# Two copies of ScalarE change places in the dispatch loops of a two-layer gated block

### What does this kernel compute?

```python
# layer 0: TOPK = 2, inner width 128            layer 1: K = 4, inner width 176
logits = xt @ Wr.T + bias
topk_val, topk_idx = jax.lax.top_k(softmax(logits), TOPK)
w = topk_val / (jnp.sum(topk_val, axis=-1, keepdims=True) + EPS)
g = jnp.einsum('th,ehi->tei', xt, Wg)
u = jnp.einsum('th,ehi->tei', xt, Wu)
y = jnp.einsum('tei,eih->teh', silu(g) * u, Wd)
routed = jnp.einsum('tke,tk,teh->th', one_hot(topk_idx, E), w, y)
x = x + jnp.tanh(g_ffn) * (routed + shared)
```

### What does the change do?

In ScalarE's two calls of `pairs`, `turned_high` (lag 2) goes ahead of `rows_out` (lag 3).

```diff
-            pairs(0, (0, rows_high), (1, rows_silu), (3, rows_out), (2, turned_high), (0, qkv_high))
+            pairs(0, (0, rows_high), (1, rows_silu), (2, turned_high), (3, rows_out), (0, qkv_high))
...
-            pairs(1, (0, rows_high), (1, rows_silu), (3, rows_out), (2, turned_high))
+            pairs(1, (0, rows_high), (1, rows_silu), (2, turned_high), (3, rows_out))
```

### What does the profiler show before the change?

One profiled execution on the slowest core, in us unless ns is written; L12 is line 12 of the kernel. 1 busy time (PEld: TensorE's weight loads), 2 busy tenths in 40 slices (PEclk: granted clock), 3 DMA queues, 4 the chain that ended last, 5 costly groups with the idle time before them and its releaser, 6 DMA issues.

```text
span 772.1 us, 13342 instructions
## 1 busy us (share of the span) xinstructions
PE 592.8 (77%) x3494; PEld 496.5 (64%) x3494; DVE 490.1 (63%) x1663; ACT 316.5 (41%) x724; POOL 313.3 (41%) x377
## 2 busy tenths in 40 slices
PE   3868998876398885169877389999689999999800
PEld 2435554555287774148766367888579999999700
DVE  4569777675354542797767678776745565555448
ACT  2657755332044552035433055444335445545400
POOL 3325336444324556452135677700004444444410
PEclk9889998668589998569996579999879999999955
DMA  7673001011356542630003246622214444444277
GB/s 250 216 241 102 1 2 43 28 43 57 98 159 187 149 145 89 226 115 1 1 28 118 74 133 199 204 86 62 83 49 133 134 127 131 139 131 129 84 283 281
DMA packets 57638, 91.97 MB, mean 119 GB/s; under 512 B 9184, under 2 KB 39840, under 8 KB 57568
## 3 DMA queue, kind: packets, MB, share of 16 engines
q1 hardware_dynamic: 46816, 61.35, 25.9%
q0 software_dynamic: 10752, 29.77, 10.6%
HBM read 54.90 MB, written 36.18 MB: 118 GB/s over the span
## 4 chain that ended last, share of the span: by engine, by line
PE 47%; DVE 20%; issue 11%; POOL 8%; DMA 7%; ACT 4%; SPq 3%; POOLq 0%; DVEq 0%; ACTq 0%
DVE x L1310 5%; PE gu_bank L1416 5%; PE pair_bank L1416 5%; PE gu_bank L1418 4%; PE gu_bank L1417 4%; PE pair_bank L1417 4%; PE pair_bank L1418 4%; PE bank L1678 3%; PE bank L1416 3%; PE bank L1417 3%; PE bank L1418 3%; DMA xs<-x_rows 3%; POOL rstd L555 3%; POOL x_rows L584 2%; POOL x L572 2%
## 5 line engine op out<-in xcount | busy, mean ns | idle before, releaser
L607 POOL DMA_INDIRECT y_rows<-ysb,dst x128 | 123.1, 962 | 216.7 <-ACT ysb L772 193.1
L584 POOL DMA_INDIRECT x_rows<-xn,xidx x96 | 101.9, 1061 | 34.3 <-issue 26.9
L1263 DVE TENSOR_TENSOR sT_lo<-bank,sT_hi 128x512 fp32r<-128x512 f32 (+1 forms) x64 | 37.9, 592 | 79.1 <-ACT sT_hi L779 79.0
L1416 PE MATMUL gu_bank<-w,sx_hi 128*128 x256 | 86.4, 338 | 1.5 <-DVE hs L1258 0.9
L1417 PE MATMUL gu_bank<-w,sx_hi 128*128 x256 | 80.4, 314 | 0.0
L1418 PE MATMUL gu_bank<-w,sx_lo 128*128 x256 | 80.4, 314 | 0.0
L555 POOL TENSOR_TENSOR rstd<-ve,mhalf 128x1 f32<-128x1 f32 x64 | 34.8, 552 | 100.8 <-DVE ve L907 100.8
L772 ACT ACTIVATE ysb<-pair_bank 128x512 f32<-128x512 f32 x64 | 38.2, 598 | 62.8 <-PE pair_bank L1733 36.8
L765 ACT ACTIVATE sgs<-gu_bank 128x352 f32<-128x352 f32 (+1 forms) x64 | 27.8, 435 | 72.5 <-PE gu_bank L1418 72.5
L1310 DVE SCALAR_TENSOR_TENSOR x<-yg,wj,x 128x256 f32<-128x256 f32 x96 | 42.1, 512 | 22.6 <-DMA yg<-y_rows 22.6
L1678 PE MATMUL bank<-ident,xs 128*128 128x128 f32 x256 | 41.8, 290 | 16.3 <-DMA xs<-x_rows 11.0
(11 more groups left out here) (274 smaller groups left out, 1764.4 us busy)
## 6 DMA issues: line engine op xcount, KB each, us to landing
xs<-x_rows SPq DMA_DIRECT2D x128, 132.0 KB
yg<-y_rows SPq DMA_DIRECT2D x24, 512.0 KB, 7.5
w_raw<-ffn_w SPq DMA_DIRECT2D x17, 384.0 KB, 3.7
raw<-ffn_w SPq DMA_DIRECT2D x22, 256.0 KB, 2.9
x_rows<-zeros SPq DMA_DIRECT2D x2, 2112.0 KB, 13.4
sh_raw<-ffn_w SPq DMA_DIRECT2D x6, 384.0 KB, 6.3
x<-x_in SPq DMA_DIRECT2D x4, 512.0 KB, 8.0
y_rows<-ysb,dst POOLq DMA_INDIRECT x128
```

The source lines that it names most:

```text
L584: pool.indirect_dma_start(x_rows[n], bass.IndirectOffsetOnAxis(ap=xidx[n][:, b, j:j + 1], axis=0), xn[n][:, b, :], None).then_inc(sent_ok[ ...
L607: pool.indirect_dma_start(y_rows[n], bass.IndirectOffsetOnAxis(ap=dst[:, s:s + 1], axis=0), ysb[n][:, i % 2, j * D:j * D + D], None).then_ ...
L1263: dve.tensor_tensor(sT_lo[n][:, i % 2, :], bank[4 + i % 2][:, 0:NH[n]], sT_hi[n][:, i % 2, :].bitcast(F32), ALU.subtract).then_inc(spa["hT ...
L1416: pe.matmul(to, w[0], xv[0], start=start, stop=False)
```

### How long did it take before?

| what | before |
| --- | --- |
| time, median of 3 runs (lowest to highest) | 774.16 us (771.69 to 775.39) |
| the profiled execution: its time, its span | 773.88 us, 772.1 us |
| TensorE matmul busy in the span | 592.8 us (77%) |
| VectorE, ScalarE, GpSimd busy | 490.1, 316.5, 313.3 us |
| chain that ended last | PE 47%, DVE 20%, issue 11%, POOL 8%, DMA 7%, ACT 4% |
| ScalarE `ysb<-pair_bank` (L772), x64 | 38.2 us, 598 ns each |
| ScalarE `sx_hi<-bank` (L758), x64 | 38.6 us, 603 ns each |

### What was expected?

TensorE alone was taken to bound the second loop, but to idle 13.1 us in the first. A gain of 0 in the second and about 0.7 us in the first gave 773.4 us, range 770.5 to 776.5.

### Faster or slower?

Run time went up by 0.87%.

The change made the kernel slower by a little under 1%. Over 14 runs each, the kernel after took 783.37 us (776.97 to 795.39) and the kernel before 777.21 us, both medians. The ratio is 1.0087, with 1.0051 to 1.0122 as its 95% interval; that is about 6.8 us (0.0087 x 777.21). The ratios here leave out runs in a slower state, over 1.5% above the fastest of their kernel, and the profiled executions of the kernel after and of the one with the swap in the second loop alone are such runs, while those of the other experiments are not.

What follows compares the result with a forecast made beforehand.

Steps and rivals of the forecast that it cites:

- TensorE alone sets the pace of the second loop: Second loop (40 pairs): TensorE, busy 154.91 of 158.00 us at a granted clock of 1.00, was taken as the only limit.
- The swap is worth 0 in the second loop: Second loop: gain 0; results' copy about 1.1 us later, next rows' high half about 0.6 us later, within the slack.
- 2.0 us in hand: Second loop: slack of the next rows' low half before the next pair's first matmul, against a 0.6 us delay.
- The copy of the turned inner rows cannot start earlier in the second loop, and starts 0.22 us earlier in the first: Second loop: copy follows four transposes anyway, no move; first loop: two transposes, copy starts at 251.44 instead of 251.66.
- The first loop gains about 0.7 us: First loop (24 pairs): earlier release of one of three rotating row buffers saves at most 1.8 us, about 0.7 taken.
- The strongest way to the other side: First loop waits for the next rows' high half behind the results' copy: 4.8 us added, 779 us; slower by over 0.5%: 0.11.

### Why was the prediction wrong?

The prediction gave 773.4 us, no measurable change, with a range of 770.5 to 776.5. The kernel after took 783.37 us, 1.0087 (1.0051 to 1.0122) of before.

**The main cause.** In the second loop the results' copy starts 0.93 us later in each step, and with it start GpSimd's two scatters of these results. In the gap that TensorE leaves between its gate/up and its down matmuls it reads the next pair's expert offsets from SBUF into registers, and with the scatters in their new place this gap grew from 7.4 to 11.3 us over 38 steps; the loop grew from 172.82 to 177.19 us. Holding back only the scatters, by a wait on GpSimd with ScalarE in its old order, gave the same 11.3 us of gaps, in a loop of 179.06 us (1.6 us of that increase are one step at a low clock, ahead of the loop's first scatter). Taking away the reads (with fixed experts, and so fixed weight addresses) with the new order in place gave gaps of one matmul pitch and a loop of 168.95 us. So late scatters are enough to bring the gaps, and without the reads they do not. That it is the reads themselves that end later, and not the computing of addresses from what they read, is inferred: the traces record neither.

**The premise: TensorE alone sets the pace of the second loop.** It rested on its busy 154.91 of 158.00 us at a clock of 1.00. It was true, and misread: what sets the pace is TensorE with its instruction stream, and that had no margin. The numbers were in the trace before. In that trace the first down matmul follows the first gate matmul by about 2.0 us in both loops: 1.87 to 2.3 us in most steps of the first loop, where the gate/up matmuls end after about 1.5 us and a gap of 0.5 to 0.9 us is left, and 1.99 to 2.13 us in the second, where the gate/up matmuls last 1.99 us. The same reads would show as a gap in the first loop and be only just covered in the second.

**The swap is worth 0 in the second loop.** This is the step that failed. It was worked out by following one of the two things that move, the next rows' high half, to TensorE; and that part was right. The high half moved back 0.44 us (0.6 forecast), the low half behind it 0.06, against 2.0 us in hand. The other thing that moves, the results' copy (1.1 us forecast, 0.93 measured), was followed nowhere. Behind it are the scatters, and with them later the loop grew by 4.4 us, 3.9 of them in the gaps.

**The copy of the turned inner rows cannot start earlier in the second loop, and starts 0.22 us earlier in the first.** Right. In the second loop it still follows the transposes. In the first it starts right behind them, as this timeline of the kernel after shows (289.14 is the end of the transposes, 289.18 the start of the copy; before, the wait was 0.31 us):

```profile
288.76 0.38 PE L1746 MATMUL bank<-ident,hs 128*128 128x128 f32 x2
...
289.18 0.38 ACT L779 ACTIVATE sT_hi<-bank 128x256 fp32r<-128x256 f32 x1 [1.04 <-PE bank L1746]
```

**The first loop gains about 0.7 us**, through row buffers that come free earlier. Wrong in sign, on the traces so far. The first loop took 96.04, 95.56 and 94.85 us in the three traced kernels that have the swap there, and 94.72, 93.01, 91.73, 94.36 and 93.33 us in the five that have not: 95.5 against 93.4 in the mean, 2.1 us more. With the swap in the first loop alone the whole took 1.0044 (0.9998 to 1.0089) of before. The gaps ahead of the down matmuls did not grow there (13.4 us before and after). TensorE's waits in the first loop (waited for: us in total, times, longest) show a gain and a loss; `xs` are the rows loaded, `sT_lo` is the low half of the turned inner rows. The kernel before, then the kernel with the swap in the first loop alone:

```profile
PE bank L1678 <- DMA xs<-x_rows: 5.1, 6, 2.0
PE pair_bank L1416 <- DVE sT_lo L1263: 2.7, 2, 1.4
```

```profile
PE bank L1678 <- DMA xs<-x_rows: 5.3, 5, 2.9
PE pair_bank L1416 <- DVE sT_lo L1263: 2.0, 2, 1.0
```

The wait for the low half of the inner rows is 2.0 us in all three traces with the swap and 2.7 in all five without. So the earlier copy did give back 0.7 us, but at TensorE itself and not through the row buffers; that this is the size forecast is luck. The wait for loads of rows went the other way, 5.8 against 4.7 us in the mean, and a step at a low clock behind the longest of these waits (told at the end) adds 0.9 us in the mean. Why the loads came later no run isolated. The 2.1 us and the second loop's 4.4 make 6.5 of the 6.8 us; the traces of the kernels before and after alone give 1.3 and 4.4.

**The strongest way to the other side** was named as the first loop waiting for the next rows' high half, with 779 us. The side was right, but not the mechanism, nor the loop that weighs most: TensorE shows no wait for that half in the first loop.

### What carries over to other kernels?

When a stage moves within an engine's order, follow everything that hangs on it, the transfers that it releases too, and not only what feeds the busiest engine: here the late scatters came back through an engine that does not wait for them. An engine that is 98% busy can still lose time to its own instruction stream: look for register reads between its matmuls, and compare the stretch around them in a part of the kernel where they show as a gap (2.0 us here) with the part where they are covered. To cut such a cost, the reads are the thing to attack: without them, and with fixed addresses, the second loop took 167.65 us, 5.2 us less than before, and lost 1.3 us by the swap instead of 4.4. That kernel multiplies rows with weights of the wrong expert, so it shows what there is to gain and not how to gain it.

### What did the runs show of the hardware?

The stretch of TensorE's stream in which it reads registers from SBUF grew when scatters of GpSimd started later, with no semaphore between the two. The scatters' start behind the first gate matmul in the second loop, and the gaps over 38 steps: 0.76 us, 7.4 us; 1.05 us, 7.7 us; 1.69 us, 11.3 us (10.1 with the swap in that loop alone); 1.77 us, 11.3 us. In the first loop a move from 0.98 to 1.47 us did not raise the gaps (13.4 us both times), so later is not always worse. The reads themselves are not in the trace, and which path the two share was not tried. The Trainium skill, DMA: Bandwidth & Descriptors, section "Latency and other measured facts", puts the floor of a `tensor_load` at about 600 ns. If each of the two reads is one such load, they make at least 1.2 us (an estimate from that page); no run here times one alone.

The loss also came in turns. In the kernel after, many steps of the second loop alternate between 4.0 and 4.4 us: the last scatter before a stalled step started about 1.05 us ahead of the gate matmul (first gate to first down matmul then 2.2 to 2.4 us), and before an undisturbed one 1.4 us ahead (2.0 us), with two exceptions. With the scatters alone held back it is much the same: about 1.0 us ahead goes with 2.3 us in most steps, about 1.2 with 2.1, about 1.4 with 2.0. A stall would thus move the next step's reads away from the scatter, and the next step would have none; that is a reading of the traces, which no run tested.

The clock made a wait for a transfer dearer than the wait itself. In the first loop TensorE waits several times for rows, and behind the longest of these waits its granted clock is at the lower level, 0.50 (1.2 GHz). Two windows of the kernel before, then two of the kernel with the swap in the first loop alone:

```profile
241.00:244.00 3.00, 3.00 (x17) 3.00 (x16) 1.41 (x5) 0.66 (x2) 1.92 (x2) 0.54 0.25 81
244.00:247.00 3.00, 3.00 (x28) 3.00 (x28) 1.72 (x7) 1.82 (x5) 0.81 (x1) 1.00 0.31 100
```

```profile
242.50:246.00 3.50, 3.47 (x17) 3.48 (x17) 0.76 (x2) 0.95 (x2) 1.92 (x2) 0.50 0.42 121
246.00:249.00 3.00, 3.00 (x18) 3.00 (x18) 1.10 (x5) 1.44 (x4) 0.00 (x0) 0.59 0.12 44
```

TensorE had waited 2.0 us in the one and 2.9 us in the other, and in the second it stayed at the lower clock about one step longer: the step that follows the wait took 5.1 us against 3.9. In all eight traces the step was 3.8 to 3.9 us where the longest wait was 2.0 to 2.7 us (four traces, none with the swap in the first loop), and 5.0 to 5.1 us where it was 2.9 to 3.4 us (the three with the swap there, and the kernel whose scatters alone were held back). That last one has the old order in its first loop, so the long step does not need the swap.
